# A four-layer model in one kernel: first layer unrolled, landmark and router phases reordered

## The diff under test

1. Layer A: all eight batches are written out, and the semaphore increments after waits (`core.met`) are dropped. The convolution of pair 2 is issued ahead of the accumulation into `y`, with a third buffer of the ring `conv`. 
2. The bound of the inverse (maxima, all-reduce over partitions, reciprocal) moves from the end of the landmark stage into layer A, whose first batch does its `xT` and half of `u` ahead of the inverse's first step.
3. Landmarks: the first half's `sim` come right after its projections, ahead of the second half's; the stores of batches 1 and 2 come ahead of the second half's landmark stores.
4. Router phases: the statistics of the first batches stand ahead of the wait for the constants. In the last two steps (j = 7 and 8) routing, ranks and scatters come earlier in each engine's order, and the third expert's products later.

```diff
-        def rounds(eng, batch, step):
-            with eng.Fori(0, B - 1) as it:
-                batch(it, False, lambda i: step(inverse_fills, it, i))
-            batch(B - 1, True, lambda i: step(inverse_fills, B - 1, i))
+        def rounds(batch, step):
+            for it in range(B):
+                batch(it, it == B - 1, lambda i: step(inverse_fills, it, i))
...
+                    convolve(it, 2)
                     for j in range(1, NP + 1):
-                        if 2 <= j < NP:
-                            convolve(it, j)
+                        if 2 <= j < NP - 1:
+                            convolve(it, j + 1)
...
                 for i in range(PROJ):
                     proj(0, i)
-                    if i % 2:
-                        pool(BATCHES_H + i // 2)
                 sim(0)
+                pool(4)
+                pool(5)
+                sim(1)
+                pool(6)
+                pool(7)
+                sim(2)
+                sim(3)
                 for i in range(PROJ):
                     proj(1, i)
-                    if i in (4, 6):
-                        turn((i - 4) // 2)
                     if i in (1, 3, 5):
-                        sim((i + 1) // 2)
-                for b in range(4, B):
-                    sim(b)
-                    turn(b - 2)
-                turn(B - 2)
-                turn(B - 1)
+                        turn(i // 2)
+                sim(4)
+                sim(5)
+                turn(3)
+                sim(6)
+                turn(4)
+                sim(7)
+                for b in range(5, B):
+                    turn(b)
...
-            ready((consts_loaded, CONSTS))
...
+            def constants():
+                ready((consts_loaded, CONSTS))
...
             statistics(0)
             statistics(1)
             normalise(0)
...
+                if j == 0:
+                    constants()
...
+                if j == B - 1:
+                    logits_of(m)
+                    route(m)
+                    first_sum(j)
+                    second_statistics(j)
+                    gated_third(m)
+                    second_normalise(j)
+                    add_third(m)
+                    place(m)
+                elif j == B:
+                    logits_of(m)
+                    route(m)
+                    place(m)
+                    gated_third(m)
+                    last_third_lo()
+                    add_third(m)
...
+                if j >= B - 1:
+                    scatter(m - 1)
...
+                if j == B - 1:
+                    route()
+                    turn_logits()
+                    attention()
+                    to_features(("s", j), "WsW2", xT)
+                    to_features(("u", m), "W1", hT)
+                    third()
+                    rank()
+                elif j == B:
+                    route()
+                    to_features(("u", m), "W1", hT, (0,))
+                    turn_logits()
+                    to_features(("u", m), "W1", hT, (1,))
+                    rank()
+                    third()
```

More of the change, by code:

```diff
@@ L254, in _ @@
                 la.load_landmarks(sp, 0)
-                for b in range(1, B):
+                for b in range(1, 3):
+                    store_a(b)
+                store_landmarks(1)
+                for b in range(3, B):
                     store_a(b)
@@ L301, in _ @@
                     if i % 2 == 0:
-                        if i:
-                            take_sums(BATCHES_H + i // 2 - 1)
                         centre(BATCHES_H + i // 2)
-                take_sums(B - 1)
+                exponentials(0)
+                take_sums(4)
+                take_sums(5)
+                exponentials(1)
+                take_sums(6)
+                take_sums(7)
                 act.wait_ge(wv_loaded, 16)
                 nc.scalar.activation(la.wv[0][:].rearrange("p k n -> p (k n)"), wv_raw, ACT.Copy).then_inc(s["wv_hi"], 1)
+                exponentials(2)
+                exponentials(3)
                 for i in range(PROJ):
                     project(1, i)
-                    if i % 2:
[L311 to L318, removed]
+                    if i in (3, 5, 7):
+                        take_turned((i - 3) // 2)
+                exponentials(4)
+                take_turned(3)
+                exponentials(5)
+                exponentials(6)
+                take_turned(4)
+                exponentials(7)
+                for b in range(5, B):
+                    take_turned(b)
             @block.gpsimd
@@ new lines, in shift, with rows @@
+                def shift(b):
+                    dve.wait_ge(*full("sim", b))
+                    v.tensor_reduce(neg_max[:, b], grid(fl.data("sim", b)), AX_X, ALU.max, negate=True).then_inc(s["max_done"], 1)
+                    dve.wait_ge(s["max_done"], b + 1)
+                    v.tensor_tensor(a[:, b], grid(fl.data("sim", b)), spread(neg_max[:, b]), ALU.add).then_inc(fl.released("sim", b), 1)
+                def rows(b):
+                    dve.wait_ge(s["exp_done"], b + 1)
+                    v.tensor_reduce(row_sum[:, b], a[:, b], AX_X, ALU.add).then_inc(s["sum_done"], 1)
+                    dve.wait_ge(s["sum_done"], b + 1)
+                    v.reciprocal(row_rcp[:, b], row_sum[:, b]).then_inc(s["rcp_done"], 1)
+                    dve.wait_ge(s["rcp_done"], b + 1)
+                    v.tensor_tensor(la.sums[:, 0, b], row_sum[:, b], row_rcp[:, b], ALU.mult).then_inc(s["rows_summed"], 1)
@@ new lines, in columns @@
+                def columns(b):
+                    dve.wait_ge(*read("aT", b))
+                    v.tensor_reduce(la.sums[:, 1, b], aT_of(b), AX_X, ALU.add).then_inc(s["columns_summed"], 1)
+                for half in range(2):
+                    first = half * BATCHES_H
+                    for b in range(first, first + BATCHES_H):
+                        shift(b)
+                        if b > first:
+                            rows(b - 1)
+                    rows(first + BATCHES_H - 1)
+                    if half == 0:
+                        dve.wait_ge(s["wv_hi"], 1)
+                        flat = [w[:].rearrange("p k n -> p (k n)") for w in la.wv]
+                        v.tensor_tensor(flat[1], wv_raw, flat[0].bitcast(F32), ALU.subtract).then_inc(s["wv_lo"], 1)
+                        for b in range(3):
+                            columns(b)
@@ L507 @@
 RESTORE = 2
+CONV_RING = 3
 INVERSE_STEPS = [("w0",)] + [
@@ L533, in layer_a @@
         probs1 = buf("probs1", [P, TT, INNER])
+        top, top_all, bound = buf("a_top", [P, 2]), buf("a_top_all", [P, 2]), buf("a_bound", [P, 1])
         neg_max1, sum1, rcp1 = (buf(n, [P, 2 * TT, NP]) for n in ("neg_max1", "sum1", "rcp1"))
@@ L598, in _ @@
             def _(sp):
[L599 to L603, removed]
+                for it in range(B - 1):
                     for k in range(4):
-                        reached(*fills.full(it, "g", k))
+                        sp.wait_ge(*fills.full(it, "g", k))
                     la.load_landmarks(sp, it + 1)
                     for g in range(GROUPS):
-                        reached(*inverse_fills.full(it, "w", RESTORE, g))
+                        sp.wait_ge(*inverse_fills.full(it, "w", RESTORE, g))
                     la.load_a(sp, it + 1)
@@ L709, in step, with inverse_bound @@
                             nc.vector.tensor_tensor(t1[:, g], i7[:], wz[:, g, :, 0, :], ALU.subtract).then_inc(s["t1_done"], 1)
+                def inverse_bound():
+                    dve.wait_ge(s["top_all_done"], 1)
+                    nc.vector.tensor_tensor(bound[:], top_all[:, 0:1], top_all[:, 1:2], ALU.mult).then_inc(s["bound_done"], 1)
+                    dve.wait_ge(s["bound_done"], 1)
+                    nc.vector.reciprocal(la.inv_bound[:], bound[:]).then_inc(s["bound_done"], 1)
+                    dve.wait_ge(s["bound_done"], 2)
                 def batch(it, last, mark):
-                    mark(0)
+                    if it:
+                        mark(0)
                     if not last:
@@ L756, in batch @@
                         nc.vector.tensor_tensor(xs, xs, fills.data("y", k)[:], ALU.add).then_inc(fills.released("y", k), 1)
+                for side in range(2):
+                    nc.vector.tensor_reduce(top[:, side:side + 1], la.sums[:, side].rearrange("p b j -> p (b j)"), AX_X, ALU.max).then_inc(
+                        s["top_done"], 1)
                 dve.sem_inc(s["stats_done"], TT)
@@ L760, in _ @@
                 dve.sem_inc(s["xn_done"], TT)
-                rounds(dve, batch, step)
+                rounds(batch, step)
             @block.gpsimd
@@ L876, in batch @@
                         first_part(it, "c", j)
-                rounds(act, batch, step)
+                rounds(batch, step)
             @block.tensor
@@ L1085, in batch @@
                                 last.then_inc(fills.filled("y", t // 2), 1)
```

(107 more changed lines are left out.)

221 lines of the change are left out of this document (89 added, 132 removed).

## What the kernel has to compute

```python
def attn_a(x, w_qkv, w_conv, w_fc, b_fc):          # 16 heads of 64, 64 landmarks
    q, k, v = split_heads(x @ w_qkv)
    q_l, k_l = mean over every 8 tokens of q and of k
    attn1, attn2, attn3 = softmax(q k_l'), softmax(q_l k_l'), softmax(q_l k')
    z = attn2' / (max(row sums) * max(column sums))          # of all batches and heads
    for _ in range(6):
        az = attn2 @ z
        z = 0.25 * z @ (13 * I - az @ (15 * I - az @ (7 * I - az)))
    out = attn1 @ z @ (attn3 @ v)
    return (out + conv13(out)) @ w_fc + b_fc

def ffn(x, ...):
    xln = ln(x); x = x + sigmoid(xln @ Wr) * (xln @ Wv) @ Wo
    h = ln(x)
    bids = confidences(h) * capital_shares * difficulty(h) + affinity(h)
    winners = argmax(bids)                                   # one of 3 experts for each token
    out = relu(h @ K[e])**2 @ V[e] for experts 0 and 1; h @ W1 * sigmoid(xln @ Ws @ W2) @ W3 for expert 2
    return x + scale * out of the winner

x = x + attn_a(layernorm(x)); x = x + ffn(layernorm(x))
x = x + attn_b(layernorm(x)); x = x + ffn(layernorm(x))
```

## The kernel as it stood

| what | value |
|---|---|
| median of 3 runs | 2524.63 us (2522.56 to 2524.73) |
| profiled execution, own time | 2525.91 us |
| its span | 2524.1 us |
| TensorE busy | 2212.3 us, 88% of the span |
| VectorE busy | 1459.8 us, 58% |
| ScalarE busy | 1029.8 us, 41% |
| GpSimd busy | 682.2 us, 27% |
| mean granted TensorE clock | 0.941 of full speed |

### One profiled run, no edit

One profiled execution on the slowest core, in us unless ns is written; L12 is line 12 of the kernel. 1 busy time (PEld: TensorE's weight loads), 2 busy tenths in 40 slices (PEclk: granted clock), 3 DMA queues, 4 the chain that ended last, 5 costly groups with the idle time before them and its releaser, 6 DMA issues. The chain is left out here.

```text
span 2524.1 us, 52175 instructions
## 1 busy us (share of the span) xinstructions
PE 2212.3 (88%) x19494; PEld 1799.4 (71%) x19494; DVE 1459.8 (58%) x3304; ACT 1029.8 (41%) x1986; POOL 682.2 (27%) x776
## 2 busy tenths in 40 slices
PE   7799999999999999699949983789999968895998
PEld 6678887888787888577749981455555536775998
DVE  2555554646374645288736653666666627874665
ACT  4333433333343333244415541355555544342554
POOL 3110110101010101156622232334334205662222
PEclk9899999999999999799979996899999988997999
DMA  6400000000000000312347756544444416112775
GB/s 212 138 10 10 10 10 10 10 10 18 2 18 2 18 2 1 103 38 88 129 166 227 225 159 153 93 82 78 77 78 84 72 59 208 43 43 92 217 240 139
DMA packets 155908, 212.85 MB, mean 84 GB/s; under 512 B 51656, under 2 KB 140000, under 8 KB 150368
## 3 DMA queue, kind: packets, MB, share of 16 engines
q1 hardware_dynamic: 142140, 191.38, 26.8%
q0 software_dynamic: 12864, 17.38, 4.1%
q10 hardware_dynamic: 672, 0.79, 0.2%
HBM read 141.80 MB, written 67.69 MB: 83 GB/s over the span
## 5 line engine op out<-in xcount | busy, mean ns | idle before, releaser
L2288 DVE TENSOR_REDUCE b_neg_max<-bank 128x1 f32<-128x512 f32 (+2 forms) x384 | 178.8, 506 | 140.6 <-PE bank L2521 138.3
L2411 ACT ACTIVATE b_probsT<-bank 128x512 f32<-128x512 f32 x320 | 183.2, 604 | 175.1 <-PE bank L2521 148.3
L2018 PE MATMUL bank<-e_hT_hi,k_rwkv 128*128 128x256 f32 x1088 | 215.0, 284 | 2.8 <-DVE e_hT_lo L1921 2.8
L2018 PEld LDWEIGHTS bank<-e_hT_hi,k_rwkv 128*128 128x128 f32 x1088 | 177.8, 192 | 3.6 <-DVE e_hT_lo L1921 3.6
L786 POOL TENSOR_TENSOR probs<-probs,rcp 128x512 f32<-128x512 f32 x64 | 66.7, 1043 | 395.3 <-DVE rcp L663 395.3
L2032 PE MATMUL bank<-v_rwkv_hi,e_hidden_hi 128*128 (+1 forms) x544 | 153.6, 282 | 0.0
L2032 PE MATMUL bank<-v_rwkv_hi,e_hidden_lo 128*128 (+1 forms) x544 | 153.6, 282 | 0.0
L2018 PE MATMUL bank<-e_hT_lo,k_rwkv 128*128 128x256 f32 x544 | 152.5, 280 | 0.0
L2032 PE MATMUL bank<-v_rwkv_lo,e_hidden_hi 128*128 (+1 forms) x544 | 152.0, 279 | 0.0
L1979 ACT ACTIVATE e_relu<-bank,k_bias 128x256 f32<-128x256 f32 x272 | 113.3, 469 | 73.6 <-PE bank L2018 62.4
L2521 PE MATMUL bank<-b_k_stacked,b_q_stacked 96*128 96x512 bf16 (+3 forms) x512 | 124.4, 304 | 0.0
(11 more groups left out here) (360 smaller groups left out, 6327.0 us busy)
## 6 DMA issues: line engine op xcount, KB each, us to landing
k_rwkv<-scratch_k SPq DMA_DIRECT2D x32, 2048.0 KB, 7.3
scratch_b_parts<-b_part SPq DMA_DIRECT2D x96, 128.0 KB, 2.1
b_q_stacked<-scratch_b_parts SPq DMA_DIRECT2D x96, 128.0 KB, 4.5
b_k_stacked<-scratch_b_parts SPq DMA_DIRECT2D x96, 128.0 KB, 4.4
e_rows<-scratch_rows SPq DMA_DIRECT2D x34, 258.0 KB, 7.6
scratch_rows<-f_hq SPq DMA_DIRECT2D x16, 516.0 KB, 7.9
x_tokens<-in_x_dram SPq DMA_DIRECT2D x8, 512.0 KB, 6.5
scratch_x_out<-x_tokens SPq DMA_DIRECT2D x8, 512.0 KB, 3.2
```

The costliest lines, as they stand in the source:

```text
L2018: last = nc.tensor.matmul(data[:, half * ROWS:(half + 1) * ROWS], ff.k_part(i % 2, a)[:, k, at:at + P], hT[b][:, i % 2, k], start=n == 0, ...
L2288: last = nc.vector.tensor_reduce(neg_max[:, half % 2, t, head + e:head + e + 1], data[:, at:at + (t + 1) * P], AX_X, ALU.max, negate=True)
L2411: nc.scalar.activation(probsT[:, ring, u], fl.data("st", pair, u)[:], ACT.Exp, scale=DB ** -0.5).then_inc(fl.released("st", pair, u), 1)
```

## Forecast, written ahead of the run

The prediction took TensorE to bound layer A, so only its idle stretches could go. Loop 13, convolution 8, landmarks 6, router starts 20 and router ends 14 summed to 61 us, giving 2464 us, between 2442 and 2488.

## Measured

New time over old: 0.9735, so faster.

The changed kernel takes 2457.42 us (median of 4 runs, 2445.45 to 2465.51); the kernel before took 2524.68 us in the same comparison (2522.56 to 2526.98). The ratio is 0.9735, 95% interval 0.9694 to 0.9776: 67 us faster, where 61 were forecast. The profiled execution took 2465.51 us, the slowest of the four, so the traces differ by 60 us and not by 67.

A forecast was written before the change was run, and what follows sets the result against it.

The forecast's parts named there:

- the rest of the kernel stays as it is: The prediction's closing assumption, after its 61 us of terms: nothing outside those terms changes; no size of its own.
- The loop's branch: Layer A's pass starts: TensorE idles 14.8 us on "issue"; written-out passes have no branch, taking 13 us off.
- The convolution: Layer A's wait for the last second part of fused weights, 16.5 us: the 1.15 us convolution moved there saves about 8.
- The landmarks' end: Stage ahead of layer A, ending with 8.95 us idle TensorE: earlier stores and a bound not awaited give back 6.
- The router starts: Both router starts, VectorE's constants waits of 9.86 and 14.08 us: statistics ahead save 8 and 12 us.
- The router ends: Router ends, 31 us from last batch's transposes to first gathered rows: routing ahead of third expert saves 8 and 6.
- The rival: Layer A written out stalls on instruction fetch, five 2.5 us stalls per batch: 100 us, about 2564 us; slower given 0.03.

## Looking back

### Why the forecast was right in its sum and wrong in its terms

**The main cause of the 67 us is layer A, which gave 42 of the 60 us by which the two profiled executions differ.** Its gain has two parts: TensorE's idle time in it fell by 29.6 us, and its busy time by 12.6 us for the same work, most of that by the clock. Layer A in the traces, in us (the changed layer holds one product of 1.15 us more, which stood ahead of it before):

| kernel | layer A | TensorE busy | TensorE idle |
|---|---|---|---|
| before | 932.3 | 892.7 | 39.6 |
| before, loop written out | 920.6 | 894.0 | 26.7 |
| before, loop written out, no increments | 897.3 | 880.3 | 17.0 |
| changed | 890.1 | 880.1 | 10.0 |
| changed, convolution put back | 899.5 | 880.9 | 18.6 |
| changed, increments put back | 896.7 | 877.6 | 19.2 |
| changed, router starts put back | 878.1 | 868.4 | 9.8 |

Four of these in the profile, in the order before, loop written out, no increments, changed. The columns are the stretch, its length, the busy time of PE, PEld, DVE, ACT and POOL, the granted clock, DMA share and GB/s:

```profile
107.75:1040.08 932.33, 892.69 (x9762) 755.50 (x9760) 506.39 (x1026) 340.12 (x655) 95.52 (x94) 0.97 0.04 10
106.81:1027.44 920.63, 893.95 (x9762) 756.57 (x9760) 506.02 (x1026) 340.14 (x655) 95.53 (x94) 0.97 0.04 10
107.64:1004.95 897.31, 880.27 (x9762) 745.87 (x9760) 500.68 (x1026) 339.55 (x655) 95.53 (x94) 0.98 0.04 10
105.59:995.69 890.10, 880.08 (x9792) 746.80 (x9792) 501.75 (x1030) 340.12 (x656) 96.06 (x95) 0.98 0.04 10
```

The idle time is the part that the experiments account for: 13.0 us went with the loop, 9.6 us with the increments (9.1 when put back), and the last 7.0 us with the rest of the change to the layer (8.6 when the convolution alone is put back). The forecast had the first and the last of these, as 13 and 8. It had no term for the increments: "the rest of the kernel stays as it is" was one step that failed, a cost of 9 us put at nothing without a reason.

The other step that failed was to take idle time for time, as if the clock stayed. By the medians the loop gave 1.7 us where 13.0 us of idle time went, and leaving out the increments as well gave another 29.7 us (2519.6 to 2489.9) where 9.6 went. Put back into the changed kernel they cost 15.4 us by the medians. The clock is not tied to the increments by these runs: with them put back TensorE's busy time did not rise. It also changes without any change in layer A: with the router starts put back layer A's code is that of the changed kernel, and it took 878.1 us at a granted clock of 1.00 instead of 890.1 at 0.98, with idle time of 9.8 and 10.0. So 12 us more or less in layer A come with the clock alone, and what sets it there stays open.

How the increments cost time: an increment stands in the engine's instruction stream between the wait and the operation that waited. It is no busy time in the profile, yet VectorE began its part of `g_lo`, the second part of the fused weights, 0.14 us after its input with the increment and 0.03 without, and TensorE began the product into the output `y` 0.88 us after `g_lo` with four increments and 0.32 without. Layer A is a chain that hands over between TensorE, ScalarE and VectorE at such places. Together they make about 1.2 us a batch (9.6 us in eight; 109.2 us for a batch of the changed kernel, with the increments 110.4). The Trainium skill, page "Perfetto Trace Analysis", section "Sequencer-only Instruction (DRAIN, etc)", says that the sequencer sends a semaphore update before it is ready for its next instruction, and that this tail is not in the profile. The rows here agree, with about 0.1 us on VectorE.

How the clock costs time: in the middle of every batch of the kernel before, around the inverse's 64-column products, the granted clock drops to half (1.2 instead of 2.4 GHz): the same 128x512 product takes 0.63 us there and 0.39 us outside. Three batches of the changed kernel, in time order and in the columns above:

```profile
333.71:445.95 112.24, 111.20 (x1229) 94.23 (x1225) 63.03 (x131) 42.52 (x83) 12.11 (x12) 0.97 0.04 11
...
558.25:669.05 110.80, 109.72 (x1228) 93.15 (x1225) 63.03 (x130) 42.52 (x83) 12.11 (x12) 0.98 0.04 11
...
778.31:887.51 109.20, 108.15 (x1228) 91.84 (x1224) 63.04 (x131) 42.52 (x83) 14.60 (x14) 1.00 0.04 11
```

Read the length beside PE's busy time and the granted clock: TensorE's instructions are the same (1,228 or 1,229), idle time is 1.04 to 1.08 us in each, and 3 us of busy time come or go with the clock.

**The loop's branch.** Forecast: 13 us back, from 14.8 us of "issue" waits. The size was right for idle time (13.0 us in the traces), but the written-out loop alone moved the median by 1.7 us, within its uncertainty. The ten runs had a median granted clock of 0.938, the kernel before 0.943. The Trainium skill, page "Runtime: NRT & Kernel Launch", section "Instruction fetch mechanics", says that a taken branch to instructions outside the fetched pages stalls the engine, and that kernels prefer unrolled code. The trace agrees that TensorE sits idle there, about 2.5 us a pass (14.8 in six), and does not show whether a fetch is the reason; the run shows that removing the wait need not pay.

**The convolution.** Forecast: 8 us, 1.15 us in each of eight batches less a little. With it put back the changed kernel took 10.0 us more, and layer A 9.4 us more, of which 8.6 us are idle time ahead of `y`. Mechanism and size right.

**The landmarks' end.** Forecast: 6 us, from 8.95 us of idle TensorE. The stretch did shrink to 4.22 us, but TensorE's first product of layer A starts at 105.59 instead of 105.85 us: up to there it was busy for 79.0 instead of 74.9 us with the same 768 products, at a granted clock of 0.88 instead of 0.90. Its transposes start 2.2 us earlier mostly because the inverse's first product (1.97 us) now stands behind them. So this term came to almost nothing, again because idle time was taken for time. This part of the change was not tried alone; the five traces that have it start layer A between 104.2 and 106.1 us, the three without it between 104.9 and 105.9.

**The router starts.** Forecast: 8 us in the first phase, 12 in the second. With the old order put back the changed kernel took 8.7 us more: nothing in the first phase (262.3 against 262.5 us) and 11 in the second (244.8 against 233.8). The forecast said that the waits go "except where weights are then awaited", and then priced the first phase as if that hardly happened. It did: the first transposes start some 10 us sooner relative to layer A's end, and then TensorE waits 8.69 us for raw weights, whose load stands in SyncE's queue behind the clears of the scratch rows and starts 24 us after layer A's end, where it was 22 before. The clears wait for empty rows, which GpSimd now makes after its own share of the first batches' statistics. Behind that wait the clock is low: the next products, of 128x512, take 0.63 us each, in the kernel before 0.39. In all the new order takes 3.6 us of idle time out of the first phase and adds 3.9 us of busy time for the same products. In the second phase TensorE needs no raw weights: 16.5 us of idle time go, 5.5 us of busy time come, and 11 us stay.

**The router ends.** Forecast: 8 and 6 us. With the old orders put back the changed kernel took 8.0 us more; by the two traces' stages 4.5 in the first phase and 1.7 in the second. Idle time accounts for 7.7 and 3.4 us, of which busy time at a lower clock took 3.2 and 1.8 back. Here the path went over to another wait. The end of the second phase before:

```profile
2298.95 0.37 SPq L1281 DMA_DIRECT2D out_dram<-x_tokens  x1
...
2303.38 0.96 POOL L1575 DMA_INDIRECT scratch_rows<-f_hq,f_position  x1 [0.30 <-issue]
...
2309.26 0.88 SPq L1889 DMA_DIRECT2D e_rows<-scratch_rows  x2
```

and after:

```profile
2240.71 0.96 POOL L1617 DMA_INDIRECT scratch_rows<-f_hq,f_position  x1 [0.30 <-issue]
...
2245.56 0.37 SPq L1290 DMA_DIRECT2D out_dram<-x_tokens  x1
...
2248.94 0.88 SPq L1984 DMA_DIRECT2D e_rows<-scratch_rows  x2
```

Before, the last scatter came 4.4 us after the last store of tokens and set the load of the rows, 5.9 us behind it. After, the scatter is issued 4.9 us ahead of the store, and the rows are loaded 3.4 us behind the store, 2.5 us of which SyncE waits for the store to land. The store stands on the third expert's products that were moved later. That the store now sets the load is read from the trace and was not tried.

**The sum.** Forecast 13 + 8 + 6 + 20 + 14 = 61. Measured, as differences of medians: loop 1.7, increments 29.7 (15.4 when put back), convolution 10.0, starts 8.7, ends 8.0; that leaves 9 of the 67 us for the bound, the landmarks and what the parts do to one another. The changed kernel's four runs spread over 20 us, so each difference to it is uncertain by about 10 us (an estimate from that spread), and the rest is not assigned. The traces say more plainly what was right. Over the whole span TensorE's idle time fell by 68.8 us (311.8 to 243.0): 29.6 in layer A (forecast 21), 4.3 ahead of it (6), 10.8 and 22.1 in the router phases (16 and 18). Its busy time for the same products fell by 12.6 us in layer A and rose by 7.4 and 8.9 us in the router phases, by 8.1 us in all. In these phases TensorE was busy at half clock for 45.5 and 38.0 us, before for 30.2 and 15.6 (counted in slices of half a microsecond), though the half clock itself did not last longer: more of the same work fell into it. So the waits were sized well in sum, the clock took back half of what the router phases gained, and the total came close in part by luck: the missed increments (9.6 us of idle time) and a better clock in layer A made up for it. The rival, a layer that stalls on fetching its instructions and ends at 2564 us, did not come: no "issue" wait longer than 0.6 us stands among TensorE's largest waits in layer A of the changed kernel.

### What to carry to other kernels

In a stage that hands over between engines, price every instruction between a wait and the operation that waits, semaphore increments too, though the profile gives them no busy time: here about a tenth of a microsecond for each that stood on the path, 1.2 us in a batch of 110. Idle time taken out of an engine is a gain only at an unchanged granted clock, so compare busy time and clock of one batch before and after, not the waits alone. When an order is moved forward, look at what else stands in the queue that the new first wait hangs on; here a load behind clears, and the low clock after the wait for it, took back a whole gain.

### What was not expected of the hardware

- TensorE's clock fell to half in the middle of a batch in which it was 99% busy (111.20 of 112.24 us), at the same place in five of eight batches, and in the last three batches of the same execution it did not. Three us hang on it in each batch. The changed kernel's runs are the longer the lower their mean granted clock is (2445.45 us at 0.955, 2465.51 at 0.945); in which stages the other executions lost it is not on record. What brings it on stays open: the 0.5 us wait that the increments put at that place does not by itself, since a batch with this wait ran at full clock, and batches without it did not. The Trainium skill, page "TensorE: Matmul & The Clock Gate", Part 1, says that how many products run at the low clock varies from run to run for the same kernel; the runs above agree.
- A hardware loop's end cost TensorE about 2.5 us a pass in idle time (14.8 us on "issue" in six passes). The Trainium skill, page "Advanced Engine Details and Errata", section "Control Flow Timing", gives branches 51 to 108 ns; the measured wait is over twenty times that, and it decides here.
- A standalone semaphore increment delayed the operation behind it by about 0.1 us on VectorE (0.14 against 0.03), and the chain of four ahead of `y` delayed TensorE by 0.56 us (0.88 against 0.32).
